# Lookup's last two tiles: scatter products that read their 48 moving columns twice

## The diff under test

`pk_scatter` gets a parameter `times`. With `times=2` the moving operand is the same 48 columns twice, as a broadcast, and the product writes 96 PSUM columns: the group's own 48 and the next 48. The next group's first product starts a new sum there and writes over the second copy. Behind a bank's last group the second copy stays in columns that nothing reads. The stationary operand, the number of products and the order stay. Tiles 6 and 7, the last two, are called with `times=2`; the other tiles keep 48 columns.

```diff
-            def pk_scatter(i, first=0, end=None):
+            def pk_scatter(i, first=0, end=None, times=1):
...
                 for g in range(first, end):
                     at = g % (n // 4) * 48
                     for k in range(BLOCKS):
-                        last = pe.matmul(
-                            B[:, 4 + g // (n // 4), at:at + 48],
-                            bt(n)[:, k, :, :, g].rearrange("p j b -> p (j b)"),
-                            aw(n)[:, :, :, k, :].rearrange("p a q (j g) -> p j a q g", j=QUAD)[:, :, :, :, g],
-                            start=(k == 0), stop=(k == BLOCKS - 1))
+
+                        terms = aw(n)[:, :, :, k, :].rearrange("p a q (j g) -> p j (a q) g", j=QUAD)[:, :, :, g]
+                        if times > 1:
+                            terms = terms.unsqueeze(1).to_broadcast([P, times, QUAD, EA * PARTS])
+                        last = pe.matmul(B[:, 4 + g // (n // 4), at:at + 48 * times],
+                                         bt(n)[:, k, :, :, g].rearrange("p j b -> p (j b)"), terms,
+                                         start=(k == 0), stop=(k == BLOCKS - 1))
                 last.then_inc(sem("pk_scattered"), 1)
...
-            pk_scatter(NT - 2)
+            pk_scatter(NT - 2, times=2)
             keep_streaming(pe, 2, 5)
...
             keep_streaming(pe, 4, 14)
-            pk_scatter(NT - 1, 0, GROUPS // 2)
-            pk_scatter(NT - 1, GROUPS // 2, GROUPS)
+            pk_scatter(NT - 1, 0, GROUPS // 2, 2)
+            pk_scatter(NT - 1, GROUPS // 2, GROUPS, 2)
```

## The computation

```python
q = (h @ Wq.T + bq).reshape(b, s, 8, 64)        # 8 heads, layer-normed
s0, s1 = l2norm(q0) @ l2norm(keys0).T, l2norm(q1) @ l2norm(keys1).T
sc0, ix0 = top_k(s0, 16); sc1, ix1 = top_k(s1, 16)
cs = sc0[..., :, None] + sc1[..., None, :]       # 16 x 16 candidates
ci = ix0[..., :, None] + ix1[..., None, :]       # expert = sum of two indices, 0 to 126
fs, pos = top_k(cs, 16); fi = take_along_axis(ci, pos)
w = softmax(fs)
act = gelu(h . expert_down[fi])
out = sum over heads and k of (act * w) * expert_up[fi]
```

## Baseline

| | |
|---|---|
| median of three runs | 506.54 us (505.95 to 507.44) |
| profiled execution, its own time | 508.51 us |
| its span in the trace | 506.3 us |
| mean granted TensorE clock | 0.801 |
| TensorE matmul busy | 386.7 us (76%), 2969 instructions |
| TensorE weight load busy | 318.7 us (63%) |
| VectorE busy | 380.2 us (75%) |
| ScalarE busy | 262.1 us (52%) |
| scatter products, whole lookup | 520, 54.1 us busy |

### Profiler output for the unedited kernel

The page is one execution under the profiler, slowest core; times in us unless marked ns, Lnnn a source line. Parts: engine busy times, 40 slices in busy tenths (PEclk is TensorE's granted clock), DMA queues, the critical chain, the costliest instruction groups (busy, mean ns, idle before and its releaser), DMA issues.

```text
span 506.3 us, 10062 instructions
## 1 busy us (share of the span) xinstructions
PE 386.7 (76%) x2969; PEld 318.7 (63%) x2970; DVE 380.2 (75%) x2223; ACT 262.1 (52%) x654; POOL 113.0 (22%) x144
## 2 busy tenths in 40 slices
PE   8799989993407566675838357999999989986995
PEld 4467766892207465555637256687888867663995
DVE  4973376897999999999999999953577641575673
ACT  3544537856384755556573835520345534443663
POOL 1400000010203122131304050000755100005775
PEclk9999998967555957575756657689999969996998
DMA  7900000000000000000000000013000000022320
GB/s 244 325 20 0 1 0 1 2 1 1 1 2 1 1 3 1 1 0 0 0 0 0 0 1 2 1 22 145 1 1 0 0 1 0 1 74 71 92 47 15
DMA packets 8175, 13.68 MB, mean 27 GB/s; under 512 B 2814, under 2 KB 5818, under 8 KB 7881
## 3 DMA queue, kind: packets, MB, share of 16 engines
q1 hardware_dynamic: 6857, 10.58, 6.3%
q0 software_dynamic: 1280, 2.64, 2.1%
HBM read 11.61 MB, written 2.11 MB: 27 GB/s over the span
## 4 chain that ended last, share of the span: by engine, by line
DVE 44%; PE 42%; issue 5%; ACT 4%; DMA 2%; POOL 0%; SPq 0%; DVEq 0%; POOLq 0%
DVE arena L1751 4%; DVE pk_iu L1765 4%; DVE pk_iu L1750 4%; DVE arena L1791 4%; PE PS L1539 3%; PE PS L1385 3%; DVE pk_raw L1742 3%; PE PS L1371 3%; PE PS L396 3%; DVE pk_raw L1758 3%; PE PS L1551 2%; DVE pk_cc L1814 2%; DVE arena L1799 2%; PE PS L1267 2%; DVE pk_c L1858 2%
## 5 line engine op out<-in xcount | busy, mean ns | idle before, releaser
L1253 PE MATMUL PS<-arena 128*128 128x48 bf16 x520 | 54.1, 284 | 61.3 <-ACT arena L851 61.3
L1253 PEld LDWEIGHTS PS<-arena 128*128 128x128 bf16 x520 | 52.6, 150 | 64.7 <-ACT arena L851 64.5
L1267 PE MATMUL PS<-wg,in_up 128*128 128x128 f32 (+1 forms) x192 | 45.9, 410 | 5.7 <-POOL wg L590 5.7
L1267 PEld LDWEIGHTS PS<-wg,in_up 128*128 128x128 f32 x192 | 39.5, 215 | 12.1 <-POOL wg L590 8.1
L847 ACT ACTIVATE arena<-eb,in_cols 128x256 bf16<-128x256 bf16 (+1 forms) x100 | 41.1, 499 | 1.0 <-DVE eb L1783 1.0
L851 ACT ACTIVATE arena<-arena 128x256 bf16<-128x256 bf16 (+1 forms) x100 | 31.9, 404 | 0.3
L651 POOL DMA_INDIRECT arena<-scratch_dram,jfrom x16 | 17.0, 1061 | 66.5 <-DVE jfrom L2126 61.9
L1186 PE MATMUL PS<-kbd,qt 128*128 128x256 f32 x56 | 23.6, 596 | 9.9 <-ACT qt L759 9.9
L574 POOL TENSOR_TENSOR pk_wn<-pk_wu,pk_wr 128x256 f32<-128x256 f32 x7 | 4.3, 618 | 109.8 <-DVE pk_wr L1870 96.3
L1750 DVE FIND_INDEX8 pk_iu<-pk_raw,arena 128x8 uint32<-128x64 f32 x128 | 28.1, 220 | 0.0
L590 POOL TENSOR_TENSOR wg<-wc,gelu 32x384 f32<-32x384 f32 (+1 forms) x24 | 22.9, 954 | 17.9 <-ACT wc L862 16.9
(11 more groups left out here) (310 smaller groups left out, 1009.1 us busy)
## 6 DMA issues: line engine op xcount, KB each, us to landing
in_mw<-in_mw_dram SPq DMA_DIRECT2D x1, 2576.0 KB
arena<-in_mw_dram SPq DMA_DIRECT2D x1, 2048.0 KB, 7.4
scratch_dram<-arena SPq DMA_DIRECT2D x2, 416.0 KB
arena<-in_pat_dram SPq DMA_DIRECT2D x1, 768.0 KB, 6.8
arena<-in_tokw_dram SPq DMA_DIRECT2D x1, 512.0 KB, 3.8
in_w<-in_w_dram SPq DMA_DIRECT2D x2, 256.0 KB, 4.1
in_uvw<-in_uvw_dram SPq DMA_DIRECT2D x1, 320.0 KB
in_qkv<-in_qkv_dram SPq DMA_DIRECT2D x1, 320.0 KB, 3.4
```

The lines of the kernel that those rows point to most:

```text
L1253: last = pe.matmul(B[:, 4 + g // (n // 4), at:at + 48], bt(n)[:, k, :, :, g].rearrange("p j b -> p (j b)"), aw(n)[:, :, :, k, :].rearrange ...
L1267: last = pe.matmul(B[:, bank, 0:QUAD * n], L["up"][:, a, :], wg[:, :, 0:n, a, q], start=(a == 0 and q == 0), stop=(a == EA - 1 and q == PA ...
```

## On the chip

Change in run time: +1.7%.

With the change the kernel takes 515.44 us (median of four runs, 514.67 to 516.15) against 506.25 us of the kernel before in the same runs (505.72 to 507.44): slower by 1.7%, ratio 1.0172 with a 95% interval of 1.0138 to 1.0206. The profiled execution took 516.15 us, its span is 513.9 us (before 506.3 us), the mean granted clock 0.796 (before 0.801).

What follows compares the result with a forecast made beforehand. TensorE's own queue was taken to set the time at the end. About 1.0 us after the last scatter plus 0.3 us after tile 6 gave 1.3 us, weighed with chances and a small cost to 1.1 us: 505.4 us, range 503.8 to 507.3.

Steps and rivals of the forecast that it cites:

- The step that failed: Scatters of tiles 6 and 7: the weight load paces products at about 102 ns, so doubled columns leave their length unchanged.
- The rival named: Both scatters: moving columns and weights share the SBUF read, 28 ns more a product, near 508.3 us; slower given 0.15.
- Tile 6: After tile 6: up products wait for a weighting ending at 324.69, gain 0.3 us; if reads are shared, up to 1 us lost.
- The last tile: Last scatter, on the chain that ended last: length kept at 6.56 us; if reads are shared, 1.8 us more.
- The clock: Behind the last scatter: clock may hold at 1.00, shortening centring and ln_back, gain about 1.0 us; somewhat over even chances.

## Afterwards

### Why the prediction was wrong

**The main cause.** The kernel is 9.2 us slower because the scatter's 48 moving columns are read from places 512 bytes apart (in four runs of twelve, whose starts lie 64 bytes apart), and that reading, not the weight load and not the array, paces each product. Reading them twice took a product from 102 ns to 183 ns: 80 ns for 48 columns, 1.67 ns each, where the array takes one in 0.42 ns at 2.4 GHz and 0.83 ns at 1.2 GHz, as the filler products show (fourteen of 512 columns in 3.02 us, five in 2.13 us). With 96 columns that lie side by side, and the weights and the number of products as in the change, a product took 62 ns and the kernel 503.0 us; with columns 4 bytes apart it took 64 ns and the kernel 505.0 us.

**The step that failed.** The prediction saw that the scatter kept its pace of 102 ns at clock 0.50 and at 1.00. It concluded rightly that the array is not the limit, and then: "the weight load is, which is busy all through", so that "I expect the scatters to keep their length". The first half excludes the array only. Both operands are read from SBUF, and the moving one can be the slow one at any clock. That the load was busy for the whole stretch said nothing either: one weight load is shown with 150 ns before and after the change, while a product came every 102 and every 183 ns, so the loads of the kernel before overlapped and filled the stretch. With 12 of the 48 moving columns, and the same weights, the pace was 63 ns; so the load needs at most 63 ns and not 102 ns. The change's two scatters grew from 6.6 us to 12.0 and 11.7 us.

**The rival named.** The prediction's slow case had columns and weights share the read and divided 102 ns evenly over 128 + 48 columns: 0.58 ns a column, 28 ns more a product, 508.3 us. The direction was right, the term was 28 ns where 80 ns was measured. The even division was the error: a moving column costs 1.67 ns here and a weight far less (placing all 128 side by side saved 18 ns a product). There is some interplay of the two: with the weights side by side as well as doubled moving columns the product took 164 ns instead of 183 ns, and the kernel 513.02 us. How the reads are arranged inside the chip to give this was not tried further.

**Tile 6.** In its slow case the prediction let tile 6's scatter cost at most 1 us, out of 1.8 us, so it saw a slack of about 0.8 us. The waiting for VectorE behind that scatter was 1.1 us, and an earlier rise of the clock gave back another 0.4 us; what was missed is again the size of the term, 5.4 us instead of 1.8 us. With tile 6 alone doubled, the kernel took 510.02 us, and the stretch from tile 6's scatter to the end of the last up products was 3.56 us longer. The prediction also had tile 6's up products wait for VectorE's weighting, which ended at 324.69 us. In the kernel before they started at 325.32 us, straight behind the four fillers, so TensorE's own queue held them.

**The last tile.** It was rightly held to lie whole on the path: doubled alone it made that stretch 5.14 us longer, and the kernel took 510.53 us, against 506.55 us before. The whole kernels' ratio puts the cost at 2.1 to 5.2 us.

**The clock.** The prediction gave somewhat over even chances that the clock would hold at 1.00 through the last scatter, worth 1.0 us. It fell before the scatter's middle, earlier in it than before, and centring and `ln_back` took 2.65 us, against 2.58 us before. This goes with the failed step: the doubled scatter put through 96 columns in 183 ns, or 0.52 a ns, against 0.47 a ns before (48 in 102 ns), so the array was hardly busier. Where the columns were cheap (96 side by side, 62 ns a product at full clock), the clock rose during tile 6's scatter and held at 1.00 behind the last. There the last up products started 1.54 us behind the scatter instead of 2.58 us, held by VectorE's last weighting: the 1.0 us that the prediction had. With 12 columns the clock neither rose nor held. Both last scatters were 4.0 us long (3.99 and 4.05 us), so the columns have a part of their own; that the shorter scatter has one too is likely but wasn't tried alone. The Trainium skill, in "TensorE: Matmul & The Clock Gate", Part 1: The HAM clock gate, says that the gate follows how busy the engine has recently been; this pair of runs agrees with it.

**Why the distance matters.** With the moving columns 2 or 4 bytes apart 96 of them ran at 62 and 64 ns a product, with 512 bytes between them at 183 ns. The Trainium skill, "SBUF — State Buffer", section "Door 1: The DMA port swizzle", states that SBUF has lines of 16 bytes, that accesses in one line run at full bandwidth and that each access which crosses to a new line pays. By that rule near columns share lines and the change's columns each need their own; the runs agree. They don't show that lines are the reason: no run reads the scatter's columns between 4 and 512 bytes apart. And something finer than near and far is at work, for the first tile's scatter, with columns 576 bytes and weights 72 bytes apart, took 92 ns a product where tile 6's, with 512 and 64 bytes, took 105 ns at the same clock (both counted with the last product's latency, so that 102 ns stands as 105 ns here).

### What to carry to other kernels

A pace that doesn't follow the clock excludes the array, and leaves both operands' reads; to tell them apart, count products in a window with more or fewer moving columns before you name one. Look at how far apart the moving operand's columns lie in memory before you call extra columns free: here 96 near columns cost less than 48 spread ones. An engine that is shown as busy throughout need not be the limit, when its operations overlap. Filler work for the clock should be cheap to feed: here, reading slow columns twice bought 0.05 columns a ns and cost over 5 us a scatter.

### What the runs showed of the hardware

- A moving column in bfloat16, read 512 bytes behind the last in runs of twelve, costs 1.67 ns at either clock (80 ns for 48); at 2 or 4 bytes apart, 96 columns take no longer than 12 spread ones (62 and 64 against 63 ns a product at full clock).
- A product with 128 weights that lie 64 bytes apart and few or near moving columns runs every 62 to 64 ns, while the trace shows a mean duration of 161 to 176 ns for one such load in these last scatters: the shown duration is not the pace.
- Placing the weights side by side saved 18 ns a product (183 to 164 ns) while the moving columns were spread.
- With columns 576 and weights 72 bytes apart a product of 48 columns ran every 92 ns, with 512 and 64 bytes every 105 ns, both at clock 0.50 and counted with the last product's latency.
- Behind a last scatter of 4.0 us the clock stayed at 1.00 with 96 columns a product and fell to 0.50 with 12.
